# Causal masking of score units 6 and 7 moved from TensorE mask products to GpSimd selects; the last chunk masked on TensorE alone

## The diff under test

`selected(c, u)` is true for units 6 to 11 of a sequence in every chunk but the last. Selected units are masked by GpSimd after the exponential; all others by a bf16 mask product added to the scores. So units 6 and 7 lose their mask products (60 of them) and get selects on 2 x 128 columns in the first 15 chunks, and in the last chunk the 8 selects of units 8 to 11 become mask products of 512 columns. The products with V for pair 3 of a sequence now wait for GpSimd rather than for ScalarE, and in the last chunk all of them wait for ScalarE.

```diff
+        FIRST_SELECTED = 2 * GROUPS - 2
+
+        def selected(c, u):
+
+            return u >= FIRST_SELECTED and c.index < last_chunk
...
                 def keep_causal(c, m):
 
                     pool.wait_ge(exp_done, 2 * UNITS * c.index + m + 1)
-                    unit = probs[:, m % PT, :].rearrange("p (i s) -> p i s", i=LANES)
+                    lanes = LANES if m % UNITS >= 2 * GROUPS else 2
+                    unit = probs[:, m % PT, :].rearrange("p (i s) -> p i s", i=lanes)[:, :, 0:P]
                     pool.affine_select(out=unit, in_=unit, compare_op=ALU.is_ge, fill=0.0, base=0,
-                                       pattern=[[0, LANES], [1, P]], channel_multiplier=-1).then_inc(causal_done, 1)
+                                       pattern=[[0, lanes], [1, P]], channel_multiplier=-1).then_inc(causal_done, 1)
...
-                        if 2 * pair % UNITS >= 2 * GROUPS:
+                        if selected(p, 2 * pair % UNITS):
                             keep_causal(p, 2 * pair)
                             keep_causal(p, 2 * pair + 1)
...
-                    last = pe.matmul(by_lane, keys, q[rows, g, lanes, queries], start=True, stop=(u >= 8), skip_group_check=True)
-                    if u < 8:
+                    last = pe.matmul(by_lane, keys, q[rows, g, lanes, queries], start=True, stop=selected(c, u), skip_group_check=True)
+                    if not selected(c, u):
                         last = pe.matmul(by_lane[:, :, 0:P], ident_b[:], mask_ts[:, lanes, :], start=False, stop=True, skip_group_check=True)
...
-                    if u < GROUPS:
+                    if not selected(c, 2 * u):
                         pe.wait_ge(exp_done, 2 * UNITS * c.index + 2 * (n + 1))
                     else:
-                        pe.wait_ge(causal_done, GROUPS * (2 * c.index + b) + 2 * (u - GROUPS + 1))
+                        pe.wait_ge(causal_done, (UNITS - FIRST_SELECTED) * (2 * c.index + b) + 2 * (u + 1) - FIRST_SELECTED)
```

## What the kernel has to compute

```python
xn = _layernorm(x, axis=-1)
# inside the attention block, 16 heads of width 8, S = 256
scores = jnp.einsum('bhse,bhte->bhst', Q, K) * scale
causal = jnp.tril(jnp.ones((S, S), bool))
scores = jnp.where(causal[None, None], scores, -1000000000.0)
attn = jax.nn.softmax(scores, axis=-1)
ctx = jnp.einsum('bhst,bhtd->bhsd', attn, V)
...
x = x + attention_and_mlp(xn, ...) + experts(xn, ...)
```

## The kernel as it stood

| what | value |
|---|---|
| median of 3 runs | 979.71 us (977.4 to 981.52) |
| the profiled execution's own time | 980.29 us |
| its span | 978.3 us |
| busy share of the span | PE 95%, DVE 71%, ACT 54%, POOL 52% |
| mask products on PE (L1071) | 256, 72.9 us busy, 285 ns each |
| selects on POOL (L673) | 128, 83.7 us busy, 663 ns each |
| 545 to 575 us (end of attention) | PE busy 23.42 of 30.00 us, POOL 15.37 |
| mean granted TensorE clock | 0.982 |

### Profiler output for the unedited kernel

The page is one execution under the profiler, slowest core; times in us unless marked ns, Lnnn a source line. Parts: engine busy times, 40 slices in busy tenths (PEclk is TensorE's granted clock), DMA queues, the critical chain, the costliest instruction groups (busy, mean ns, idle before and its releaser), DMA issues. The chain is left out here.

```text
span 978.3 us, 25174 instructions
## 1 busy us (share of the span) xinstructions
PE 926.0 (95%) x7588; PEld 729.7 (75%) x7594; DVE 697.6 (71%) x3195; ACT 531.6 (54%) x1248; POOL 511.0 (52%) x685
## 2 busy tenths in 40 slices
PE   4689999999999989999999889999999999999997
PEld 4356565666666666666666569999999999989996
DVE  5868989877878768887787835555555554568887
ACT  2573555555655546555665645555555555564442
POOL 9342443577777767767776725444444444431010
PEclk9699999999999999999999999999999999999999
DMA  9486463554555554443442042222222221248884
GB/s 246 123 255 212 172 214 116 141 150 133 159 154 143 145 145 132 131 135 116 134 139 85 19 114 67 66 64 67 66 67 64 66 67 53 76 154 218 234 224 132
DMA packets 139765, 127.12 MB, mean 130 GB/s; under 512 B 17338, under 2 KB 121908, under 8 KB 139636
## 3 DMA queue, kind: packets, MB, share of 16 engines
q1 hardware_dynamic: 116336, 68.94, 25.9%
q0 software_dynamic: 20592, 56.43, 18.4%
q10 hardware_dynamic: 2708, 0.15, 0.2%
HBM read 57.15 MB, written 42.60 MB: 102 GB/s over the span
## 5 line engine op out<-in xcount | busy, mean ns | idle before, releaser
L1464 DVE CUSTOM_DVE_ANT_0 att_masked_st<-att_m_ps,att_mask_st 128x128 bf16<-128x128 f32 (+1 forms) x1024 | 308.6, 352 | 82.7 <-PE att_m_ps L1046 38.2
L858 ACT ACTIVATE att_probs<-att_t_ps 128x512 f32<-128x512 f32 x384 | 229.5, 599 | 187.7 <-PE att_t_ps L1071 151.4
L1706 POOL DMA_INDIRECT y_scratch<-moe_y,moe_row_now x136 | 131.2, 965 | 153.8 <-DVE moe_y L1960 111.3
L666 POOL DMA_INDIRECT slot_x<-xs,att_slot_now x128 | 127.8, 998 | 71.6 <-PE att_t_ps L1071 39.2
L1954 DVE TENSOR_TENSOR moe_hidden<-moe_gate,moe_up_ps 128x352 f32<-128x352 f32 x136 | 70.9, 521 | 111.5 <-ACT moe_gate L1881 109.1
L1881 ACT ACTIVATE moe_gate<-moe_gate_ps 128x352 f32<-128x352 f32 x136 | 63.1, 464 | 97.1 <-PE moe_up_ps L1766 97.1
L1783 PE MATMUL moe_y_ps<-w_down,moe_hidden_t 128*128 (+1 forms) x816 | 114.0, 276 | 1.5 <-DVE moe_y L1960 1.2
L673 POOL TENSOR_SCALAR_AFFINE_SELECT att_probs<-att_probs 128x512 f32<-128x512 f32 x128 | 83.7, 663 | 41.4 <-PE att_t_ps L1069 22.9
L1783 PEld LDWEIGHTS moe_y_ps<-w_down,moe_hidden_t 128*128 128x128 f32 (+1 forms) x816 | 101.8, 191 | 3.0 <-issue 2.7
L1464 DVE DVE_READ_ACCUMULATOR2_ANT att_row_max<- 128x1 f32 x1024 | 84.3, 82 | 0.1
L1069 PE MATMUL att_t_ps<-att_odd_stack,att_k_stack 97*128 97x512 f32 x192 | 80.6, 422 | 3.5 <-DMA att_odd_stack<-att_neg_max 3.5
(11 more groups left out here) (269 smaller groups left out, 2097.7 us busy)
## 6 DMA issues: line engine op xcount, KB each, us to landing
att_k_stack<-att_qk_parts POOLq DMA_DIRECT2D x96, 128.0 KB
slot_x<-xs POOLq DMA_DIRECT2D x17, 516.0 KB, 3.6
xs<-slot_x SPq DMA_DIRECT2D x34, 258.0 KB, 2.9
xs<-xn_scratch SPq DMA_DIRECT2D x32, 256.0 KB
mlp_rows<-y_scratch POOLq DMA_DIRECT2D x16, 512.0 KB, 5.4
even_stack<-att_qk_parts SPq DMA_DIRECT2D x192, 32.0 KB
att_odd_stack<-att_qk_parts SPq DMA_DIRECT2D x192, 32.0 KB
first_words<-in_L_attn_hidden_states SPq DMA_DIRECT2D x8, 512.0 KB, 8.0
```

What stands on the lines that cost most here:

```text
L666: pool.indirect_dma_start(env["slot_x"][:], bass.IndirectOffsetOnAxis(ap=slot_now[c.parity][:, col:col + 1], axis=0), xs[c.parity][:, t, k ...
L858: act.activation(probs[:, m % PT, :], t_ps[m % 2][:], ACT.Exp).then_inc(exp_done, 1)
L1464: last = dve.tensor_tensor_reduce(out=masked_st[m % 2][:, part], in0=m_ps[m % 2][:, part], in1=mask_st[:, SEQ - width:], scale=1.0, scalar ...
L1706: pool.indirect_dma_start(env["y_dram"][:], bass.IndirectOffsetOnAxis(ap=row_now[q.parity][:, t:t + 1], axis=0), y[c.parity][:], None).the ...
```

## On the chip

The edit hardly moved the run time (-0.31%).

The kernel with the change took 976.00 us (median of 20 runs, 973.57 to 978.82), the kernel before 979.55 us (974.17 to 982.67). The ratio is 0.9969 with a 95% interval of 0.9956 to 0.9981: 3.0 us less, between 1.9 and 4.3.

What follows compares the result with a forecast made beforehand. TensorE was taken to bound the middle of attention, with GpSimd's list as the possible new wait. Gains of 2.4 + 0.7 + 2 = 5.1 us gave 974.5 us, range 967.5 to 982.

Steps and rivals of the forecast that it cites:

- TensorE sets the pace: Middle of attention: TensorE is busy 29.94 of 30 us, so work taken off it there shortens the chunk.
- A pair of mask products is worth 0.3 us, with a little going to VectorE: Units 6 and 7: 0.15 us per removed product, 9 us in all at most, a little lost waiting for VectorE's row maxima.
- GpSimd gives back 0.2 us in each half of chunks 3 to 14: Added selects delay units 8 and 9's selects, giving back 0.2 of 0.3 us; 24 halves gain 0.1 us each, 2.4 us.
- The middle gains 3.1 us: Chunks 0 to 14: 2.4 us from 24 halves of chunks 3 to 14 plus about 0.7 us from chunks 0 to 2.
- The 0.7 us for chunks 0 to 2: Chunks 0 to 2: having no scatters on GpSimd, they gain about 0.7 us.
- The last chunk gains 2 us: Last chunk: 3.0 us of TensorE waits for selects go, eight wide mask products cost 2 us, partly in idle time; net about 2.
- The strongest way to slower, 0.6 us of wait in each half: Units 8 and 9's selects: TensorE waits 0.6, not 0.2 us; 0.3 us net cost in 24 halves; 0.12 for over 0.5% slower.

## Looking back

### Why the prediction was right in direction and where it was off

The forecast was 974.5 us, 5.1 us less than before. Measured were 976.0 us and 3.0 us less (1.9 to 4.3), within the range given. It is 0.3% faster, so not the case that was held likeliest (over 0.5% faster, 0.48) but the next one (within 0.5%, 0.40).

A half below is one sequence of a chunk, 12 slots. The last stretch is the time from ScalarE's last copy of the row maxima to the first copy of the expert stage.

**Main cause.** Nearly all of the measured gain comes from the last chunk. With that part alone (all masks of the last chunk on TensorE, the other 15 chunks as before) the kernel took 976.32 us, 2.7 us less by its ratio, and its last stretch was 20.87 us instead of 23.05. Of these 2.2 us, 1.0 comes from attention itself, where the selects no longer stand between the exponential and the product with V. The other 1.2 us comes behind it: the selects were GpSimd's last work, and the expert stage had to wait for GpSimd. The selects for units 6 and 7 of the first 15 chunks save TensorE about as much as they cost through GpSimd.

**TensorE sets the pace: right.** It is busy 29.96 of 30 us in the middle of attention after the change too.

**A pair of mask products is worth 0.3 us, with a little going to VectorE: the size was off.** One product was worth 0.13 us, 0.25 to 0.26 a pair (from score unit 6 to 7 it was 0.96 us instead of 1.09, from 7 to 8 1.35 instead of 1.48). Then 0.08 to 0.10 us goes to the row maxima, since the next of them has to wait until VectorE has read the last (from score unit 8 to 9 0.79 us instead of 0.69). A kernel with neither product nor select for units 6 and 7 of the first 15 chunks was 0.16 us shorter in each half. That makes 30 x 0.16 = 4.8 us, where at most 9 had been counted. Its median was 970.29 us. The Trainium skill (TensorE: Matmul & The Clock Gate, "Back-to-back issue gap") gives about 81 ns for a 128-column and 131 ns for a 512-column matmul in a stream of loads and matmuls; the 0.13 us seen here for 256 columns lie at the upper end of that span.

**GpSimd gives back 0.2 us in each half of chunks 3 to 14: this step failed.** The order of events was foreseen rightly: against score unit 7 the scatter starts 1.36 us later than before, and the selects of units 8 and 9 0.69 us later (0.55 had been worked out). But the product with V that needs them had 0.67 us of slack, and it did not come due 0.3 us earlier, as TensorE had saved only 0.16 us by then. On the times of the trace before, it would be due at 313.05 and not at 312.9, and the selects end at 312.95 and not at 313.05. So in an ordinary half the selects still end 0.10 us ahead of it, and it starts 0.32 us after its score unit, as before. In seven halves GpSimd's list is longer, by a renumbering of rows (two copies and 0.80 us until the next scatter) or by a scatter together with a K part between the last two pairs' selects. Each of these costs 0.47 to 0.69 us against the kernel with neither product nor select. Together that is 4.0 us, against 4.8 us forecast from 24 halves; that the two sums are near each other is luck. Putting the products back in chunks 11 to 14 alone brought 972.86 us, 2.8 us under the changed kernel. Selecting only in the 8 halves with the longer list gave 978.04 us, only in the other 22 it gave 973.65 us.

**The middle gains 3.1 us: too much.** It follows from the two steps before. By the medians the change and the last chunk's part alone differ by 0.3 us. By the stretches the middle saved 2.0 us in chunks 1 to 10 and lost 1.7 us in chunks 11 to 14. The 0.7 us for chunks 0 to 2 stood without a working (6 x 0.3 would be 1.8), but with 0.16 us a half it would be 1.0.

**The last chunk gains 2 us: right in size, partly by luck.** The forecast took 3.0 us of waits for selects and set against them eight wide mask products at 2 us in all, some of it in idle time. TensorE's busy time in the last stretch rose by 1.8 us, as counted. But the 3.0 us were waits of its weight loads. Its matmuls stood idle for selects only 1.8 us, and these waits went. So did 0.8 of the 1.0 us in which it waited for VectorE's context, which had not been counted. Attention's last result was therefore stored only 1.0 us earlier after the last row maxima (19.90 us instead of 20.87). The other 1.2 us was not in the forecast: between the stages all engines wait for one another, and GpSimd's drain (an instruction that ends when the engine's earlier work is done) came last in all eight traces. It takes 6.9 us with nothing left to do, and in the kernel before it ended 7.0 us after the last select. With the selects as GpSimd's last work that was 1.3 us after the other engines, without them 0.1 us.

**The strongest way to slower, 0.6 us of wait in each half.** Waits of that size are there, but in seven halves and not in 24. It had been priced near 985 us; 24 x 0.3 us more, less 0.7 and 2, would be 984.2, and either lies outside the range given.

**What stays open.** The profiled executions differ by 5.4 us and the medians by 3.0 to 3.6. In the profile of before, one wait of 2.8 us for the row maxima's DMA in chunk 9 made a half 4.35 us longer than the others of its kind (18.87 against 14.52 us). The two halves in which such waits occur took 29.4 to 29.8 us in the four kernels that saved TensorE time in the 22 halves with the shorter list, and 31.7 to 34.1 us in the four that did not. Three of the latter four also lost 1.7 us there to a lower clock (see below), and none of the former did. Whether this is more than chance was not tested. The time behind attention went from 403.5 to 410.4 us in the eight profiles, and what moved it was not looked into. The kernel with both product and select took 986.63 us, and its attention explains only about 5 of the 10 us over the kernel with the last chunk's part alone. What GpSimd's drain waits for is not shown either.

### What to carry to other kernels

Before moving work to an engine that looks free on average (52% busy here), write down its list for the tightest two slots, in order, with the gaps between DMA issues. The same selects cost nothing in 22 halves of a chunk and 0.5 to 0.7 us in seven. Place such work by list length and keep the old form where the list is full. Price a small matmul by the starts of its neighbours and not by its busy time (0.13 us against 0.28), then see which engine waits next. Where the other work runs out, as in the last chunk, a hop to another engine is pure latency, and more matmul work can be the shorter way. Look also at which engine ends a stage last: work taken off its end can be worth more than the waits that are seen in the stage (1.2 us against 1.0 here).

### What the runs showed of the hardware

VectorE and GpSimd slow each other in the last chunk. VectorE's product of two operands in SBUF (L1513, 128x704) took 0.89 us by itself and 1.97 us beside GpSimd's addition at 556.21. Timeline of the kernel before, VectorE and GpSimd:

```profile
546.99 0.89 DVE L1513 TENSOR_TENSOR w_gate_up<-w_gate_up,even_stack 128x704 fp32r<-128x704 f32 x1
...
556.21 1.78 POOL L651 TENSOR_TENSOR att_xn_both<-att_xn_both,out_bias 128x512 f32<-128x512 f32 x1
...
556.77 1.97 DVE L1513 TENSOR_TENSOR w_gate_up<-w_gate_up,even_stack 128x704 fp32r<-128x704 f32 x1
```

GpSimd's addition itself takes 1.29 us in the middle of attention. Two selects took 1.87 us there at 552.80, against 1.24 to 1.39 us in the middle of attention. The Trainium skill (SBUF — State Buffer, "SBUF: two separate sides") has a port pair that these two engines share, which one of them holds for a whole instruction, and names VectorE's operations with two inputs in SBUF among those that need it. The trace agrees: the longer of the two durations ends 0.75 us after GpSimd's addition. With the selects gone from this chunk, GpSimd is busy 8.21 us there instead of 13.63, and VectorE 11.15 instead of 13.73, with the same 21 instructions.

A wait of TensorE can cost twice. After the 2.8 us wait for the row maxima's DMA, the granted clock of the kernel before fell to its lower level, 1.2 of 2.4 GHz. The wait in the timeline:

```profile
361.66 0.49 PE L1069 MATMUL att_t_ps<-att_odd_stack,att_k_stack 97*128 97x512 f32 x1 [2.77 <-DMA att_odd_stack<-att_neg_max]
```

Busy time by engine, and the clock, around it:

```profile
357.00:361.60 4.60, 1.89 (x25) 1.23 (x23) 2.88 (x15) 1.19 (x2) 1.97 (x4) 1.00 0.39 103
361.60:368.00 6.40, 6.34 (x48) 4.77 (x48) 2.22 (x15) 2.21 (x4) 3.41 (x4) 0.73 0.36 112
```

The granted clock is 1.00 in the stretch with the wait and 0.73 in the 6.4 us after it, which is 3.5 us at half speed (0.27 x 6.4 / 0.5) and costs 1.7 us of work. The same fall also stands behind a wait of 1.4 us and one of 1.7 us for that DMA in chunk 9 of two other kernels (the one with the last chunk's part alone, and the one with selects only in the 8 halves with the longer list). No fall follows a wait of 2.1 us in chunk 5 of the kernel with both product and select. So the length of the wait alone does not decide it.

GpSimd's drain at the end of a stage is long. In the kernel before it ends 6.96 us after the last select. In the seven others it takes 6.93 us, though GpSimd's last cast has ended 2.7 us before it begins (555.03 and 557.75 in the changed kernel). The drains of ScalarE, TensorE and VectorE end within 0.04 us of their last work there.
